# First layer norm: two batches of X per inverse root, four load buffers, loop written out

### What is the reference?

```python
def _layernorm(x, axis=-1, eps=1e-05):
    m = jnp.mean(x, axis=axis, keepdims=True)
    v = jnp.var(x, axis=axis, keepdims=True)
    return (x - m) / jnp.sqrt(v + eps)
...
for i in range(DEPTH):                       # DEPTH = 6
    x = attn_layer(shift_tokens(x), Wqkv[i], ...) + x    # window 32, 16 heads of 64
    x = ffn_layer(shift_tokens(x), ln_g[i], ...) + x
...
xn = _layernorm(x)
x = x + attention(xn, Wq, Wk, Wv) + stack(xn, ...)
```

### Which lines change?

Two batches of X go together through the first layer norm: the statistics of both (eight tiles) are written into new tiles `two_bst` and `two_mv`, one inverse root of eleven steps is taken on 128x8 elements for both, and then the two are normalised. The four load buffers that `xin` has are all used, so that batches 0 to 3 are loaded at the start and batch b + 4 once batch b is normalised. The loops of VectorE and of the loads on SyncE are written out; those of TensorE and ScalarE stay.

```diff
+        two_bst = sb("two_bst", [128, 2 * TILES, 6])
+        two_mv = sb("two_mv", [128, 2 * TILES, 2])
+        two_ln = sb("two_ln", [128, 3, 2 * TILES])
...
-        x_in = [sem(f"first_x{j}") for j in range(2)]
+        x_in = [sem(f"first_x{j}") for j in range(4)]
...
-                for b in range(2):
+                for b in range(4):
                     sp.dma_start(xin[:, b], X[b, :, :].rearrange("(t p) d -> p t d", p=128)).then_inc(x_in[b], 16)
...
-                with sp.Fori(1, BATCH // 2) as pair:
-                    for j in range(2):
-                        b = pair * 2
-                        sp.wait_ge(f_norm, b + (j - 1))
-                        sp.dma_start(xin[:, j], X[bass.ds(b + j, 1), :, :].rearrange("o (t p) d -> p (o t) d", p=128)).then_inc(x_in[j], 16)
+                for b in range(4, BATCH):
+                    sp.wait_ge(f_norm, b - 3)
+                    sp.dma_start(xin[:, b - 4], X[b, :, :].rearrange("(t p) d -> p t d", p=128)).then_inc(x_in[b - 4], 16)
...
-            def first(b, j, pair):
-                dve.wait_ge(x_in[j], pair * 16 + 16)
-                ln_statistics(xin[:, j], lnv[:, :], f_bn, f_ag, f_norm, b)
+            def first_two(pair):
+
+                var, root, tmp = two_ln[:, 0, :], two_ln[:, 1, :], two_ln[:, 2, :]
+                at = pair % 2 * 2
+                wait(dve, f_norm, pair * 2)
+                for j in range(2):
+                    dve.wait_ge(x_in[at + j], pair // 2 * 16 + 16)
+                    for t in range(TILES):
+                        nc.vector.bn_stats(two_bst[:, j * TILES + t, :], xin[:, at + j, t, :]).then_inc(f_bn, 1)
+                dve.wait_ge(f_bn, pair * 2 * TILES + 2 * TILES)
+                nc.vector.memset(var, 1e-5).then_inc(f_ag, 1)
+                for t in range(2 * TILES):
+                    nc.vector.bn_aggr(two_mv[:, t, :], two_bst[:, t, :]).then_inc(f_ag, 1)
+                dve.wait_ge(f_ag, pair * 10 + 9)
+                nc.vector.tensor_tensor(var, var, two_mv[:, :, 1], ALU.add).then_inc(f_ag, 1)
+                dve.wait_ge(f_ag, pair * 10 + 10)
                 for k in range(NEWTON):
-                    ln_newton_step(k, f_ag, f_newton, b)
-                wait(dve, f_tr, b - 1)
-                ln_normalise(xin[:, j], qk[:, j, 0, :].rearrange("p (t d) -> p t d", t=TILES), lnr, f_newton, b * NEWTON + NEWTON, f_norm, b)
-
-            pairs(dve, first)
+                    rsqrt_step(k, var, root, tmp, f_newton, pair * NEWTON)
+                dve.wait_ge(f_newton, pair * NEWTON + NEWTON)
+                for j in range(2):
+                    wait(dve, f_tr, pair * 2 + j - 1)
+                    for t in range(TILES):
+                        c = j * TILES + t
+                        m = nc.vector.tensor_scalar(qk[:, j, 0, t * 128:t * 128 + 128], xin[:, at + j, t, :], two_mv[:, c, 0:1], root[:, c:c + 1],
+                                                    ALU.subtract, ALU.mult)
+                    m.then_inc(f_norm, 1)
+
+            for pair in range(BATCH // 2):
+                first_two(pair)
```

### Where does the old version spend its time?

How to read it: one execution, slowest core, us unless ns; L and a number is a source line. 1 busy time by engine, 2 the same in 40 slices (tenths; PEclk the granted TensorE clock), 3 DMA queues, 4 the chain that set the end, 5 groups by cost and what they waited for, 6 DMA issues and landing times.

```text
span 3511.2 us, 158490 instructions
## 1 busy us (share of the span) xinstructions
PE 3240.8 (92%) x64656; PEld 2541.7 (72%) x64656; DVE 2815.1 (80%) x6588; ACT 2640.8 (75%) x4953; POOL 2879.3 (82%) x2552
## 2 busy tenths in 40 slices
PE   3899998999998999999999999999999999999968
PEld 2677777777777777777777777777777777777735
DVE  7778888878878877888887788888788887887746
ACT  4677877777787778777877878787787777778635
POOL 4999888888988888898888889888888888898500
PEclk9999999999999999999999999999999999999989
DMA  3122322222322222232222232222222222222201
GB/s 88 50 64 68 85 71 63 69 65 63 86 76 54 77 64 63 74 81 60 73 68 65 70 80 73 55 77 65 67 78 69 61 69 64 68 70 63 73 16 39
DMA packets 169997, 235.39 MB, mean 67 GB/s; under 512 B 44486, under 2 KB 65476, under 8 KB 169284
## 3 DMA queue, kind: packets, MB, share of 16 engines
q1 hardware_dynamic: 169284, 225.30, 24.4%
HBM read 21.75 MB, written 2.10 MB: 7 GB/s over the span
## 4 chain that ended last, share of the span: by engine, by line
PE 53%; DVE 19%; issue 14%; ACT 11%; POOL 2%; ACTq 0%; DVEq 0%; DMA 0%; POOLq 0%
PE ps L464 12%; PE ps L471 11%; PE ps L588 8%; PE ps L512 7%; PE ps L551 4%; PE ps L490 4%; PE ps L524 4%; DVE t L925 3%; DVE smax L1110 3%; ACT qk L705 3%; DVE roots L951 2%; DVE dsub L1114 2%; DVE gate L1016 2%; ACT L731 2%; DVE bst L880 1%
## 5 line engine op out<-in xcount | busy, mean ns | idle before, releaser
L1198 POOL TENSOR_TENSOR qk<-qk,rot 128x512 f32<-128x512 f32 x768 | 990.1, 1289 | 120.0 <-DVE t L925 116.4
L1201 POOL TENSOR_TENSOR qk<-qk,t 128x512 f32<-128x512 f32 x768 | 986.1, 1284 | 69.4 <-DVE t L925 9.5
L925 DVE TENSOR_TENSOR t<-ps,rot 128x512 f32<-128x512 f32 x768 | 527.7, 687 | 393.2 <-ACT qk L705 382.8
L1211 POOL TENSOR_TENSOR qk<-qk,roots 128x512 f32<-128x512 f32 x768 | 792.0, 1053 | 6.7 <-DVE roots L997 6.7
L766 ACT ACTIVATE pT<-ps 128x512 f32<-128x512 f32 x384 | 229.9, 599 | 536.7 <-PE ps L471 536.7
L464 PE MATMUL ps<-wqkv_hi,xh 128*128 128x512 f32 x1152 | 568.0, 493 | 58.3 <-ACT qT L740 44.3
L934 DVE TENSOR_REDUCE roots<-sq 128x8 f32<-128x512 f32 x768 | 521.8, 679 | 0.0
L708 ACT ACTIVATE sq<-qk 128x512 f32<-128x512 f32 x768 | 485.1, 632 | 24.4
L705 ACT ACTIVATE qk<-ps 128x512 f32<-128x512 f32 x768 | 456.7, 595 | 61.4 <-PE ps L464 61.3
L471 PE MATMUL ps<-ident,qk 128*128 128x128 f32 x3072 | 462.2, 273 | 15.3 <-POOL qk L1211 12.5
L471 PEld LDWEIGHTS ps<-ident,qk 128*128 128x128 f32 x3072 | 379.7, 141 | 129.8 <-POOL qk L1211 16.8
(11 more groups left out here) (117 smaller groups left out, 6028.3 us busy)
## 6 DMA issues: line engine op xcount, KB each, us to landing
vw<-v_sb SPq DMA_DIRECT2D x1152, 128.0 KB
vw<-v_sb SPq DMA_DIRECT2D x768, 64.0 KB, 2.1
wqkv_raw<-L_ffn_Wqkv SPq DMA_DIRECT2D x36, 256.0 KB, 3.4
qk<-L_attn_X SPq DMA_DIRECT2D x16, 256.0 KB, 2.9
wo_sb<-L_ffn_Wo SPq DMA_DIRECT2D x6, 512.0 KB, 4.0
out<-t SPq DMA_DIRECT2D x8, 256.0 KB, 2.3
w_raw<-L_ffn_W SPq DMA_DIRECT2D x6, 341.0 KB, 3.3
w_sb<-L_ffn_W SPq DMA_DIRECT2D x12, 57.0 KB
```

The lines of the kernel that those rows point to most:

```text
L925: nc.vector.tensor_tensor(t2[:, s, kind, :].rearrange("p (h a d) -> p h a d", a=2, d=DH // 2), x, sin, ALU.mult).then_inc(rotated, 1)
L1198: nc.gpsimd.tensor_tensor(x, x, cos, ALU.mult).then_inc(cos_done, 1)
L1201: nc.gpsimd.tensor_tensor(y, y, t2[:, s, kind, :], ALU.add).then_inc(summed, 1)
L1211: nc.gpsimd.tensor_tensor(x, x, r, ALU.mult).then_inc(normed, 1)
```

### What were the times without the change?

| | |
|---|---|
| time, median of 3 runs | 3510.87 us (3509.82 to 3513.06) |
| time of the profiled execution | 3513.07 us |
| its span in the profile | 3511.2 us |
| mean granted TensorE clock, share of full speed | 0.983 |
| busy PE / DVE / ACT / POOL | 3240.8 / 2815.1 / 2640.8 / 2879.3 us |
| chain that ended last, by engine | PE 53%, DVE 19%, issue 14%, ACT 11%, POOL 2% |

### What happened to the run time?

The edit hardly moved the run time (-0.42%).

| | before | changed |
|---|---|---|
| median of 6 runs each | 3511.97 us (3507.52 to 3516.65) | 3496.71 us (3493.87 to 3502.43) |
| profiled execution: own time, span | 3513.07, 3511.2 us | 3494.91, 3493.1 us |
| first projection of the first body starts | 51.81 us | 41.27 us |

The ratio of the times is 0.9958, with a 95% interval of 0.9945 to 0.9971: the changed kernel is faster, by 15.3 us in the medians where 9.6 were forecast, and 3496.71 us lies under the forecast range of 3498.5 to 3506 us.

The account below looks back on a forecast made before the run. The prediction took VectorE's serial work to bound the first stage, with the 48 bodies and the last stage simply shifting. Four pairs times 2.4 us saved 9.6 us, giving 3501.3 us, with a range of 3498.5 to 3506 us.

Parts of the forecast that it names:

- VectorE sets the end of the first stage and the bodies only shift: First stage: VectorE's serial work sets its end; what it saves starts the bodies earlier, 48 bodies and last stage simply shift.
- eight columns cost what four cost: Inverse root in the first stage: eleven steps, about 0.2 us each whatever they hold, 2.18 us for four; eight should cost the same.
- The sum, four pairs at 2.4 us: First stage: each pair loses one inverse root, 2.18 us, and one addition of epsilon, about 0.2 us; 9.6 us in all.
- ScalarE's copies of the last two batches: End of the first stage: these copies follow each other more closely, which may give back 0.1 us.
- the long integer steps at the start cost the same in either kernel: First batch on VectorE: the long integer step, 3.44 us instead of 0.17, is paid once in either kernel.
- The rival, that written-out code runs at first-pass pace: VectorE's first stage: code met first costs about 4.1 us in three further pairs, 12.3 against 9.6 us, giving 3513.5 us.
- The range: Time of the whole changed kernel: 3498.5 to 3506 us around 3501.3 us; faster by over 0.2% given 0.77.

### Why the kernel got faster, and why by more than was forecast

**The main cause.** The first layer norm is a serial piece of VectorE's work ahead of everything else, and one inverse root for two batches makes it 10.8 us shorter; TensorE's first projection starts at 41.27 us instead of 51.81, and the 48 bodies and the last stage follow that much earlier. This is shown: when thirteen idle steps per pair, with all else of the change kept, put the start of the changed kernel back to 51.72 us, it took 3507.7 us, against 3496.8 without them and 3509.4 for the kernel before.

**That VectorE sets the end of the first stage and the bodies only shift: right.** In the traces of before and after the first three bodies run 10.5 us apart, to within 0.02 us. Later the lead moves between 9.0 and 17.4 us, at places that the change does not touch.

**That eight columns cost what four cost: right.** Eleven steps took 2.18 us on 128x4 and 2.22 us on 128x8.

**The sum, four pairs at 2.4 us: 9.6 us, mis-sized by 1.2.** The forecast took out one root and one addition of epsilon per pair and left the rest as it was. In the traces of before and after, a pair beyond the first saved 2.75 us (9.70 to 6.95): the root 2.14, the addition 0.20, and 0.41 because eight statistics, eight aggregations and eight normalisations in a row pay the end of a dependent series once instead of twice (1.82 to 1.69 us, 0.82 to 0.67, 2.30 to 2.17). The first pair saved 2.55 us. That makes 10.80 us where 9.6 were forecast; ScalarE's copies of the last two batches gave back 0.27 us, where 0.1 was forecast, so that 10.54 us are left where 9.5 were forecast, 1.0 more. That the long integer steps at the start cost the same in either kernel was nearly right: the two together took 4.45 us before and 4.74 in the changed kernel.

**The rival, that written-out code runs at first-pass pace, 4.1 us more in each further pair: wrong in size, and in its cause.** With the loop written out and four buffers, but without the pairing, VectorE took 4.99 us for a batch instead of 4.85, 0.14 us more, and the first projection came 0.84 us later. The long integer steps in the first pair end as GpSimd's memsets end (9.70 and 9.68 us; see the last part), and the later pairs, written out and run for the first time as well, have none: 0.17 us each.

**The range: this step failed, with the sum.** The forecast took 3510.87 us, the median of three runs 3.2 us apart, as a firm base, had no term for the scatter between executions, and gave 2.8 us below its value of 3501.3 us. In 23 more runs the kernel before took 3500.55 to 3516.84 us, a spread five times as wide, and the mean of all 29 is 3509.3 us; the mean of eleven runs of the changed kernel is 3497.3 us. The difference is 12.0 us, with a standard error of 1.3 (worked out from the scatter of the runs, 4.7 and 3.3 us). The shift of 10.5 us would be a ratio of 0.9970, inside both intervals that were measured (0.9945 to 0.9971 and 0.9949 to 0.9975). What is left beyond the shift is 1.5 us, and not clear of zero. So the 4.6 us from 3501.3 down to the measured 3496.71 us are made up thus: 1.0 us is the sum's, 1.6 us is the base, which lay above the mean of the 29 runs, 0.6 us is the median of six runs, which lay under the mean of the eleven, and 1.5 us stay open. With the sum right and the base as it was, the forecast would have been 3500.3 us; that the measured time lies lower still is scatter, as far as the runs can tell.

**Where the scatter comes from** is read from six traces (before, changed, and one each of the four further runs), and no run isolated it. First, TensorE waits for VectorE at the start of a layer (3.3 us at the start of the third layer, in the first profiles of both kernels), its granted clock falls to the lower level, and how long it stays there differs from execution to execution. Over the first four bodies of a layer, in 30 cases (the second to the sixth layer of each trace), the clock was low for 3.4 to 17.1 us, and these bodies took 274.6 to 280.1 us, 0.37 us more for each microsecond of low clock (correlation 0.97). Second, at one place of body 36 TensorE stops among matmuls that wait for nothing, and the body is lengthened there by 0 to 6.1 us (the last part says what the traces show of it). Between the first two profiles both fell in favour of the changed kernel: 78.5 against 68.3 us of low clock over the bodies, which at 0.37 is 3.8 us, and 2.1 us of the stop. That is most of the 6.9 us by which their bodies differed. The runs without a trace agree: over the 23 runs of the kernel before, the mean granted clock lay between 0.981 and 0.986, and the lower it was, the longer the run (correlation -0.83).

**What stays open.** Whether an earlier start also moves the layer boundaries to a better or worse place was not settled: with six of the eleven steps left out of the kernel before, the start came 8.9 us earlier and the time fell by 11.1 us, with an interval that allows either. What all runs of before and changed leave beyond the shift, 1.5 us with a standard error of 1.3, bounds such an effect to a few microseconds. The changed kernel with and without the idle steps, where only the start differs, bounds it closer: eleven runs each, means 3508.1 and 3497.3 us, 10.8 us for 10.45 us of start, so 0.4 us with a standard error of 1.4.

### What carries over to other kernels?

Work that stands alone ahead of a long pipeline is worth its full length: a chain of small dependent steps costs by the step (0.2 us here, at four columns and at eight alike), so batch independent problems into one chain, and count that the operations around it also pay the end of a series once less often. Before giving a range, look at how far runs of the same program lie apart, and treat three runs as three draws: here the scatter was larger than the error of the sum. When two profiles differ by more than the change explains, follow one instruction per iteration through both, and see whether the lead moves at places that the change touches.

### What did the runs show of the hardware?

**VectorE's integer steps wait for GpSimd's memsets.** GpSimd's timeline of the changed kernel:

```profile
6.16 3.52 POOL L1203 MEMSET v_sb<- 128x4096 f32 x1
9.62 1.40 POOL L1203 MEMSET gate<- 114x1536 f32 x1
```

The first integer step on 128x8 elements begins at 6.27 us and ends at 9.70, as the memset of `v_sb` ends (9.68); the second begins at 9.74 and ends at 11.05, as that of `gate` ends (11.02). In later pairs, with no memset beside them, each takes 0.17 us. In the kernel before it is the same: there the steps lasted 1.01 and 3.44 us and ended 0.02 to 0.03 us after the memsets of `kT` and `v_sb`. The multiplications and additions of floats do not wait. In the kernel before, seven of them start while the memset of `gate` runs (VectorE first, then GpSimd), and each takes 0.16 us, as later without a memset:

```profile
9.75 0.16 DVE L869 TENSOR_TENSOR lnt<-lnr 128x4 f32<-128x4 f32 x1
9.95 0.16 DVE L871 SCALAR_TENSOR_TENSOR lnt<-lnt,lnv 128x4 f32<-128x4 f32 x1
...
9.64 1.40 POOL L1182 MEMSET gate<- 114x1536 f32 x1
```

No run took the memsets away; the reading rests on these ends. The Trainium skill, "SBUF — State Buffer", section "Who interferes with whom", says that a `tensor_scalar` of VectorE that uses two ports and an instruction of GpSimd exclude each other for the whole instruction; the ends of the steps and of the memsets, 0.02 to 0.03 us apart, agree; whether these steps use two ports no trace shows.

**At layer boundaries, each microsecond at the low clock went with 0.37 us of time.** This is the slope over the 30 cases above. The Trainium skill, "TensorE: Matmul & The Clock Gate", section "Terms", puts the penalty at the time at low clock times one minus the clock's share, which at 0.5 would be 0.5 us for each; the measured 0.37 is less, and here decides. That the other engines hide the rest is likely, and was not tried.

**TensorE can stop inside a run of matmuls that wait for nothing that the profile names.** In five of six traces it stopped after 33 of 64 matmuls, at the same place of body 36, for 2.5 to 3.5 us; the body took 2.1 to 6.1 us longer; in four of the five the granted clock then fell to its lower level, for 3.4 or 6.8 us. In all five the same transfer of the kind "instruction" (16 KB on DMA queue 8, the 384th of 518) landed inside the stop, and TensorE went on 1.4 to 1.6 us behind its landing; in the sixth trace, without a stop, it had landed 5.1 us before these matmuls began. That TensorE waited for its own program there fits all six traces. It was not tried, and why the transfer came late five times is not known.
